# Attention softmax: moving the subtraction of every second group's maxima to GpSimd, and one copy and one part of the keys to ScalarE

**Trace summary.** The page is one execution under the profiler, slowest core; times in us unless marked ns, Lnnn a source line. Parts: engine busy times, 40 slices in busy tenths (PEclk is TensorE's granted clock), DMA queues, the critical chain, the costliest instruction groups (busy, mean ns, idle before and its releaser), DMA issues.

```text
span 917.8 us, 15077 instructions
## 1 busy us (share of the span) xinstructions
PE 804.3 (88%) x5110; PEld 588.1 (64%) x5111; DVE 499.2 (54%) x1161; ACT 382.3 (42%) x835; POOL 182.2 (20%) x172
## 2 busy tenths in 40 slices
PE   4467399999999999999999868897688899999997
PEld 3356287788865555555555435454467788888886
DVE  4468865553342232223222497888765775666644
ACT  5468545142221111111111388687763525343222
POOL 0087110056311111111111533334000000000000
PEclk9778699999999999999999999999978999999999
DMA  8448640032501111111114800021002205050040
GB/s 295 145 166 307 252 173 1 1 127 77 192 20 47 46 40 46 40 46 40 46 41 138 296 9 14 1 82 70 1 2 48 47 0 117 1 113 4 13 105 23
DMA packets 33578, 74.14 MB, mean 81 GB/s; under 512 B 4400, under 2 KB 20400, under 8 KB 31888
## 3 DMA queue, kind: packets, MB, share of 16 engines
q1 hardware_dynamic: 30112, 64.03, 21.9%
q0 software_dynamic: 3408, 9.34, 2.8%
HBM read 61.73 MB, written 16.78 MB: 86 GB/s over the span
## 4 chain that ended last, share of the span: by engine, by line
PE 52%; DVE 17%; ACT 8%; issue 5%; DVEq 4%; DMA 1%; POOLq 0%; POOL 0%; SPq 0%
PE t_y_ps L2128 7%; PE t_up L2109 7%; PE t_gate L2109 4%; PE f_y L1716 4%; PE a_turned L956 3%; PE t_h_turned L2117 3%; PE a_score L934 2%; PE a_score L935 2%; PE a_score L936 2%; ACT a_pr L1066 2%; ACT a_hhi L1117 2%; DVE a_sc L1256 2%; DVE a_hid L1410 2%; PE a_proj L833 1%; PE f_gate L1697 1%
## 5 line engine op out<-in xcount | busy, mean ns | idle before, releaser
L2163 ACT COPY t_hidT<-t_h_turned 128x512 f32<-128x512 f32 x39 | 22.9, 586 | 192.7 <-PE t_h_turned L2117 192.7
L1066 ACT ACTIVATE a_pr<-a_sc,a_nmx 128x128 f32<-128x128 f32 x256 | 78.1, 390 | 12.4 <-DVE a_nmx L1259 12.1
L2089 POOL DMA_INDIRECT outputs<-t_y,t_dest x39 | 37.4, 959 | 200.3 <-DVEq L2186 200.3
L2109 PE MATMUL t_gate<-W,t_xT 128*128 x156 | 73.7, 595 | 1.2 <-DVE t_xT L2171 1.2
L2128 PE MATMUL t_y_ps<-W,t_hidT 128*128 x312 | 73.9, 380 | 0.8 <-ACT t_hidT L2163 0.8
L2109 PE MATMUL t_up<-W,t_xT 128*128 x156 | 73.4, 593 | 0.0
L2171 DVE COPY t_xT<-t_x_turned 128x256 f32<-128x256 f32 x39 | 16.6, 424 | 98.8 <-PE t_x_turned L2099 98.8
L1117 ACT CAST a_hhi<-a_hid 128x512 fp32r<-128x512 f32 x48 | 29.8, 620 | 80.0 <-DVEq L1411 79.2
L2128 PEld LDWEIGHTS t_y_ps<-W,t_hidT 128*128 128x128 f32 x312 | 56.3, 190 | 7.5 <-issue 1.5
L1413 DVE TENSOR_TENSOR a_hlo<-a_hid,a_hhi 128x512 fp32r<-128x512 f32 x48 | 33.2, 693 | 35.2 <-ACT a_hhi L1117 35.2
L1106 ACT ACTIVATE a_act_g<-a_score 128x512 f32<-128x512 f32 x48 | 28.7, 597 | 55.7 <-PE a_score L936 55.5
(11 more groups left out here) (386 smaller groups left out, 2018.5 us busy)
## 6 DMA issues: line engine op xcount, KB each, us to landing
W<-in_w_dram SPq DMA_DIRECT2D x9, 1536.0 KB, 8.5
a_cb<-comb_rows SPq DMA_DIRECT2D x16, 512.0 KB, 7.8
W<-m_rows SPq DMA_DIRECT2D x14, 512.0 KB, 4.8
slot_tokens<-in_blank_rows_dram SPq DMA_DIRECT2D x1, 5031.0 KB, 22.6
t_x<-slot_tokens SPq DMA_DIRECT2D x39, 129.0 KB, 2.1
a_raw<-in_w_dram SPq DMA_DIRECT2D x3, 1536.0 KB, 6.8
a_picked<-outputs SPq DMA_DIRECT2D x8, 512.0 KB, 8.0
X<-in_x_dram SPq DMA_DIRECT2D x4, 512.0 KB, 5.9
```

The lines of the kernel that those rows point to most:

```text
L1066: last = act.activation(pr[s % 2][:, g, i], sc[s % 2][:, g, i], ACT.Exp, bias=nmx[s % 2][:, g, i:i + 1])
L2089: pool.indirect_dma_start(y_dram, bass.IndirectOffsetOnAxis(ap=dest[p][:, 0:1].bitcast(U32), axis=0), y[p][:], None).then_inc(y_stored[p], 16)
L2109: last = pe.matmul(out[p][:], xT[p][:, k], W[:, ds(e, 1), at:at + HID], start=(k == 0), stop=(k == KT - 1))
```

**Old kernel.**

- median of three executions: 923.28 us
- profiled execution: 919.63 us, span 917.8 us
- mean granted TensorE clock: 0.955 of full speed
- busy share of the span: PE 88%, DVE 54%, ACT 42%, POOL 20%
- attention steps: about 540 to 695 us of the span

**Reference program.**

```python
q = _split_heads(hidden_states_query @ Wq.T + bq)
k = _split_heads(hidden_states_key @ Wk.T + bk)
v = _split_heads(hidden_states_key @ Wv.T + bv)
scores = jnp.einsum('bhqd,bhkd->bhqk', q * scale, k)
scores = scores + ((1.0 - attention_mask) * -10000.0)[:, None, :, :]
probs = jax.nn.softmax(scores, axis=-1)
ctx = jnp.einsum('bhqk,bhkd->bhqd', probs, v)
x = x + jnp.tanh(g_xattn[1]) * ctx      # heads joined
```

**Patch.** In groups 1 and 3, GpSimd adds the negative maxima to the scores in place, and ScalarE then makes the four heads' exponentials in one instruction, without a bias. Groups 0 and 2 stay as they were. The copy of turned group 1 goes from VectorE to ScalarE, as does the first of the two parts (n = 0) of each later chunk's keys. GpSimd's own order is changed: the addition to X stands two steps later in its program's loop (for the same sample), and the weights are split in eighths, two in a step.

```diff
-        by_dve += [part for part in parts if part not in first_parts and part[1] in "kv"]
+        by_dve += [part for part in parts if part not in first_parts and (part[1] == "v" or part[1:] == ("k", 1))]
-        by_act += [part for part in parts if part not in first_parts and part[1] in "qx"]
+        by_act += [part for part in parts if part not in first_parts and (part[1] in "qx" or part[1:] == ("k", 0))]
...
+            def pieces(s, half):
                 if 2 <= s < 6:
-                    quarter(0, s - 2)
+                    piece(0, 2 * (s - 2) + half)
                 elif 7 <= s < 11:
-                    quarter(1, s - 7)
-                pool.wait_ge(o_ready, s + 1)
-                pool.tensor_tensor(X[:, s, :], X[:, s, :], o_sb[s % 2][:], ALU.add).then_inc(added, 1)
-                if s in (CH, 2 * CH):
-                    penalties(s // CH + 1)
+                    piece(1, 2 * (s - 7) + half)
+
+            def centre(s, g):
+
+                pool.wait_ge(max_ready, 2 * s + g // 2 + 1)
+                part = sc[s % 2][:, g]
+                pool.tensor_tensor(part, part, nmx[s % 2][:, g].rearrange("p (i o) -> p i o", o=1).broadcast_to([128, 4, 128]),
+                                   ALU.add).then_inc(centred_ready, 1)
+
+            for s in range(B + 2):
+                if s < B:
+                    centre(s, 1)
+                if s >= 2:
+                    pool.wait_ge(o_ready, s - 1)
+                    pool.tensor_tensor(X[:, s - 2, :], X[:, s - 2, :], o_sb[s % 2][:], ALU.add).then_inc(added, 1)
+                pieces(s, 0)
+                if s < B:
+                    centre(s, 3)
+                pieces(s, 1)
+                if s in (6, 11):
+                    penalties(2 + (s == 11))
...
             def exps(s, g):
-                act.wait_ge(max_ready, 2 * s + g // 2 + 1)
                 wait(act, turned_ready, 4 * (s - 2) + g + 1)
-                for i in range(4):
-                    last = act.activation(pr[s % 2][:, g, i], sc[s % 2][:, g, i], ACT.Exp, bias=nmx[s % 2][:, g, i:i + 1])
+                if g % 2:
+                    act.wait_ge(centred_ready, 2 * s + g // 2 + 1)
+                    last = act.activation(pr[s % 2][:, g], sc[s % 2][:, g], ACT.Exp)
+                else:
+                    act.wait_ge(max_ready, 2 * s + g // 2 + 1)
+                    for i in range(4):
+                        last = act.activation(pr[s % 2][:, g, i], sc[s % 2][:, g, i], ACT.Exp, bias=nmx[s % 2][:, g, i:i + 1])
                 last.then_inc(exp_ready, 1)
...
                 if s >= 1:
-                    keep_turned(s - 1, 0)
-                    keep_turned(s - 1, 2)
+                    for g in range(3):
+                        keep_turned(s - 1, g)
...
-                if past:
-                    keep_turned(s - 1, 1)
```

More of the change, by code:

```diff
@@ L629, in attention_feed_forward @@
         score_ready, score_free, max_ready, exp_ready = sem("score_ready"), sem("score_free"), sem("max_ready"), sem("exp_ready")
+        centred_ready = sem("centred_ready")
         turned_ready, prT_act, prT_dve, pv_ready = sem("turned_ready"), sem("prT_act"), sem("prT_dve"), sem("pv_ready")
@@ L698, in wait_prT @@
         def wait_prT(eng, s, g):
-            if s >= 0:
-                eng.wait_ge(prT_dve if g % 2 else prT_act, 2 * s + g // 2 + 1)
+            if s >= 0 and g == 3:
+                eng.wait_ge(prT_dve, s + 1)
+            elif s >= 0:
+                eng.wait_ge(prT_act, 3 * s + g + 1)
         def step(u, c):
@@ L783, in _, with piece @@
             split(rw_raw[:], rw[:, 0].rearrange("p k e -> p (k e)"), rw[:, 1].rearrange("p k e -> p (k e)"))
-            def quarter(b, n):
+            def piece(b, n):
                 pool.wait_ge(raw_loaded[0], 16 * (b + 1))
-                cols = slice(n * WN // 4, (n + 1) * WN // 4)
+                cols = slice(n * WN // 8, (n + 1) * WN // 8)
                 whi, wlo = blocks[b]
-                pool.tensor_tensor(whi[:, cols], raw[0][:, cols], cst[:, C_ONE:C_ONE + 1].broadcast_to([128, WN // 4]), ALU.mult)
+                pool.tensor_tensor(whi[:, cols], raw[0][:, cols], cst[:, C_ONE:C_ONE + 1].broadcast_to([128, WN // 8]), ALU.mult)
                 pool.drain()
                 last = pool.tensor_tensor(wlo[:, cols], raw[0][:, cols], whi[:, cols].bitcast(F32), ALU.subtract)
-                if n == 3:
+                if n == 7:
                     last.then_inc(split_done, 1)
-            for s in range(B):
+            def pieces(s, half):
                 if 2 <= s < 6:
-                    quarter(0, s - 2)
+                    piece(0, 2 * (s - 2) + half)
                 elif 7 <= s < 11:
-                    quarter(1, s - 7)
-                pool.wait_ge(o_ready, s + 1)
-                pool.tensor_tensor(X[:, s, :], X[:, s, :], o_sb[s % 2][:], ALU.add).then_inc(added, 1)
-                if s in (CH, 2 * CH):
-                    penalties(s // CH + 1)
+                    piece(1, 2 * (s - 7) + half)
[16 more added lines that the diff above has]
+                    penalties(2 + (s == 11))
         @block.tensor
@@ L943, in down @@
                 if u == 0:
-                    pe.wait_ge(prT_act, 2 * B)
-                    pe.wait_ge(prT_dve, 2 * B)
+                    pe.wait_ge(prT_act, 3 * B)
+                    pe.wait_ge(prT_dve, B)
                 for part, h, ready in ((0, hhi, hhi_ready), (1, hlo, hlo_ready)):
@@ L1040, in keep @@
                 else:
+                    wait(act, score_ready, CH * (c - 1))
                     for par in range(2):
```

**Predicted.** A ring of waits, 8.05 us a step, was taken to pace most steps. Eleven steps giving about 7.5 us, plus most of TensorE's 2.1 us of key waits, made about 9 us: 914.0 us, range 906 to 921 us.

**Outcome.** New time over old: 0.9867, so faster.

The changed kernel took 907.82 us (median of four executions, 906.28 to 909.23), the kernel before 922.50 us (median of four, 917.72 to 923.67). The measured ratio is 0.9867 with a 95% interval of 0.9841 to 0.9894: 922.5 x 0.0133 = 12.3 us less, by the interval 9.8 to 14.7 us. It isn't the quotient of the two medians, which is 0.9841. It agrees with the quotient of the changed kernel's mean, 907.79 us, and the mean of 25 executions of the kernel before that were measured with the first experiments, 919.98 us. The profiled execution took 906.93 us, its span 905.1 us, against 919.63 and 917.8 us before.

A forecast was written before the change was run, and what follows sets the result against it.

The forecast's parts named there:

- the sum: Whole kernel: about 7.5 us from eleven steps plus most of TensorE's 2.1 us of key waits, about 9 us faster.
- ring of waits: Waits through VectorE, ScalarE and TensorE pace most steps, 8.05 us between sets of exponentials; about 0.9 us less a step.
- the rival: VectorE's busy time, 7.4 of 8.0 us in two windows, sets the steps; 12 us or more from copy and key part.
- The sizes of the instructions: Exponentials and subtraction: wide exponential 0.6 us, GpSimd's 512 columns 1.0 to 1.3 us, a set from 2.44 to about 2.0 us.
- ScalarE could take the copy at no price: The 0.60 us copy of turned group 1 leaves the ring for a gap in which ScalarE waited for TensorE anyway.
- steps with query projections: TensorE is nearly full in steps with query or key projections, so these have little to give.
- The key steps: Moving one key part shortens VectorE's work in two steps; most of TensorE's 2.1 us of waits for keys should go.
- The danger named for a slower time: GpSimd's second subtraction comes late behind the addition and weights; a microsecond lost in eight steps, 931 us; slower by over 1%: 0.08.
- the ring steps: Eleven steps without query or key projections, 0.6 to 0.8 us each, about 7.5 us, stopped by ScalarE's some 7 us a step.
- the last five steps: Five of the eleven steps without query or key projections, counted at 0.6 to 0.8 us each.

**Why the prediction held, and where the sum was short.**

The forecast was 914.0 us with a range of 906 to 921 us; the kernel took 907.82 us. Way and mechanism were right, and the sum, 9 us, lies a little under the interval of 9.8 to 14.7 us around the measured 12.3 us. The distance from forecast to measured time, 6.2 us, is only half the sum's: it was taken from 923.28 us, the median of three executions, and 25 later executions of the kernel before had a mean of 919.98 us.

**The main cause of the gain is a shorter ring of waits.** Maxima by VectorE, exponentials and the output's copy by ScalarE, the turn back by TensorE, the division by VectorE, the next maxima: this took 8.05 us from one set of exponentials to the next, and takes 6.99 us. The prediction said about 0.9 us less; it was 1.06 us, 0.52 us of it from the exponentials and 0.54 us from the copy taken out of the ring. Both halves of it were shown by themselves. With the copy of turned group 1 alone on ScalarE, a ring-bound step fell from 8.04 to 7.51 us and the kernel by 8.3 us (ratio 0.9910); with the subtraction and the wide exponentials alone it fell to 7.54 us and the kernel by 3.6 us (0.9961), though VectorE's work was as before (busy 498.9 and 499.2 us). GpSimd's new order came with the latter run and wasn't tested alone. That VectorE's busy time sets the steps, the rival, fell with the run in which ScalarE took over the copy and the key part but GpSimd subtracted nothing: VectorE then has the work of the changed kernel (busy 486.6 and 487.1 us), and only 7.2 us (0.9922, by its interval 4.1 to 10.1 us) were gained.

**The sizes of the instructions were right.** The wide exponential was put at 0.6 us and took 0.62 us, the subtraction at 1.0 to 1.3 us and took 1.04 us, and it nearly hides behind the four single exponentials (1.28 us), so that a set takes 1.92 us and not 2.44 us. The Trainium skill, "ScalarE: Activation LUTs", section "What ACT_TABLE_LOAD costs", has 280 ns + 0.833 ns a column for an activation with a per-partition bias, 186 ns + 0.833 ns without, and an overlap of about 93 ns between neighbours; the estimate by it is 387 ns for 128 columns and 612 ns for 512. The trace agrees: 391 and 619 ns.

**That ScalarE could take the copy at no price** was right: it stands in a gap of 0.81 us in which ScalarE waited for TensorE, of which 0.32 us is left after the change. In the run with this copy alone ScalarE also kept all its single exponentials, and the steps became shorter.

**That steps with query projections give nothing** was right: 8.68 us before, 8.69 us after, TensorE being full. It has become the limit in one more step, with a projection of the values and a turn of the next rows, which fell from 8.04 us only to 7.39 us, with the whole chain on TensorE.

**The key steps** were put at up to 2.1 us of TensorE's waits. They lost 1.98 and 0.61 us, but the moved key part isn't what did most of it: with it put back on VectorE and the rest of the change in place, the first key step took 9.54 instead of 8.94 us and the second stayed, and the kernel took 908.65 us (ratio 0.9885, not told apart from 0.9867). The copy of turned group 1, moved alone, had already taken 1.37 us out of the first and 0.61 us out of the second.

**The danger named for a slower time**, GpSimd coming late, didn't come about in a way that cost much, but it was close: in three of the later sets GpSimd was late by 0.23 to 0.28 us. With a second operation of 1.04 us ahead of each subtraction ScalarE waited 1.02 us for GpSimd in a set, and the kernel took 921.58 us (1.0035): the whole gain was gone. The one place where it came late by more was not foreseen: at the first sample it was still adding the routed rows to X, ScalarE waited 2.38 us, and the start, from the first addition to the first output copy, grew from 37.57 to 39.02 us. With ScalarE making all exponentials of the first sample the start was 36.42 us, though the time of the kernel, 908.01 us, was no lower.

**The term that was too small is that of the ring steps.** The prediction put eleven steps without query or key projections at 0.6 to 0.8 us each, less than the 0.9 us of its own ring, because ScalarE's work of some 7 us a step was to stop them. It didn't: in the step that fell from 8.04 to 6.99 us ScalarE is busy 6.13 us, where it was busy 6.81 us. Six of the eleven are among the first ten steps; they lost 6.5 us together, where the sum had 3.6 to 4.8 us. In one of them, which lost 1.52 us, the granted clock had been 0.80 and is 1.00, so part of that one is clock; the other five, at the full clock before and after, lost 0.65 to 1.19 us each. With the query and key steps the first ten lost 9.0 us.

**How much the last five steps gave isn't settled.** The sum counts 3 to 4 us for them. Between the two profiles they lost 50.26 - 44.49 = 5.8 us, and with the 1.5 us that the start cost the parts make 9.0 + 5.8 - 1.5 = 13.3 us, within the interval. But these steps vary between profiles with the granted clock: with the key part alone moved, which changes nothing in them, they took 46.46 us, 3.8 us less than before (the step ahead of them took 1.2 us more). In the kernel before the clock was 0.52 from 667 to 676 us, and the step there took 12.03 us; it took 9.38 us at a clock of 1.00 in the kernel with the key part alone, and 9.41 us at 0.97 with turns of the identity matrix, which nothing uses, put into TensorE's gaps. So part of the 5.8 us may be clock and not the change. The same turns left the time of the kernel before at 918.40 us (ratio 0.9996) and that of the changed kernel at 905.86 us (0.9862), neither clear of noise.

**What the change left over** was found in steps 13 and 14, where the order of VectorE's program held the ring: it makes the low half of the feed-forward's normalised rows, and waited 2.55 us for their high half from ScalarE before the next masks. With the low half made after the next sample's masks, maxima and division, these steps fell from 9.49 and 9.06 to 7.53 and 7.38 us and the kernel took 904.75 us (0.9831; its interval overlaps that of the changed kernel). With this, the first sample's exponentials by ScalarE alone and the unused turns in one step it took 902.68 us (0.9806, interval 0.9782 to 0.9831), the fastest and below the changed kernel's interval.

**What to carry to other kernels.**

Where several engines pass one sample round and the next waits for it, sum the durations along that ring, find what can stand beside it rather than in it, and stop the sum at each step's full engine: here a 0.6 us copy moved into another engine's gap took 0.53 us out of a ring step and 8.3 us out of the kernel. An engine that takes over a link must be done before its neighbour is: double the cost of the new link once, to see how much slack it has. And look for instructions that wait in program order for something the next link doesn't need.

**What the runs showed of the hardware that was not expected.**

The spread of a kernel's times often goes with the clock that TensorE was granted. The 25 executions of the kernel before that were measured with the first experiments lay between 917.0 and 923.3 us; their mean granted clock was between 0.948 and 0.962, and the correlation of the two is -0.68 (-0.86 over the 12 executions with the subtraction alone). It isn't always so: over 11 later executions of the kernel before, with clocks from 0.953 to 0.958, it was -0.20. A correlation doesn't show which causes which. Within a step the trace of the kernel before shows the order of events: scores that took 1.15 us at the full clock took 2.09 us after TensorE had idled 2.33 us.

```profile
647.72 1.15 PE L848 MATMUL a_score<-a_kbd,a_qT 32*128 32x256 f32 x16
...
655.99 0.65 PE L872 MATMUL a_out_ps<-a_prT,a_v 128*32 128x128 f32 x16 [2.33 <-issue]
...
657.84 2.09 PE L848 MATMUL a_score<-a_kbd,a_qT 32*128 32x256 f32 x16
```

GpSimd's subtractions did not slow VectorE's large operations, though both work on the scores at the same time (in one step GpSimd from 558.23 to 559.27 us, the mask's addition from 558.49 to 559.70 us): the mask's addition took 1216 ns on average before and 1217 ns after, the maxima 1220 ns in both. The Trainium skill, "GPSIMD Engine Reference", section "1. Specifications", says that the two share SBUF interfaces and contend when VectorE's instruction has two SBUF inputs or runs in a 2-port mode. The mask's addition reads PSUM and SBUF and the maxima read one tile, so neither has two SBUF inputs; whether either runs in a 2-port mode no run shows. If not, no contention was to be expected, and the times show none.
